# Sixteen written-out attention pairs, and the order of scores and maxima within a step

## The diff under test

The loop over pairs goes: all 16 pairs are written out on every engine, so semaphore values are constants, the offset `BASE` goes, and so do the extra increments of a carrier semaphore behind register waits (`wait_apart`). The slots of the ring are numbered through all pairs, and in each step the tile is made before the scores. A tile now reuses the slot of the scores of two steps before, and the scores the slot of the tile of one step before. The order of VectorE's and ScalarE's own instructions stays.

```diff
+        def score_slot(p, s):
+            return (2 * (STEPS * p + s) + 1) % RING
+        def tile_slot(p, s):
+            return (2 * (STEPS * p + s)) % RING
+        def lead_slot(m):
+            return 2 * (m - LEAD) % RING
...
         def drive(eng, body):
-            body((None, 0), False, True)
-            with eng.Fori(0, (PAIRS - 2) // 2) as it:
-                for u in (1, 2):
-                    body((it, u), True, True)
-            body((None, PAIRS - 1), True, False)
+            for n in range(PAIRS):
+                body(n, n > 0, n < PAIRS - 1)
...
-        def wait_apart(eng, semaphore, value):
-            eng.wait_ge(semaphore, value)
-            if not isinstance(value, int):
-                eng.sem_inc(carrier[eng.engine], 1)
...
             def score(p, s):
-                slot = 2 * s % RING
+                slot = score_slot(p, s)
...
-                if s == 0 and is_first(p):
-                    pe.wait_ge(reduced, BASE + LEAD - 2)
-                elif s == 0:
-                    pe.wait_ge(exp_done, at(p, STEPS))
-                elif s == 1:
-                    pe.wait_ge(reduced, at(p, STEPS, BASE + LEAD - 1))
-                elif p[0] is None and p[1] == PAIRS - 1 and s - 2 + LEAD >= STEPS:
+                if p == PAIRS - 1 and s - 1 + LEAD >= STEPS:
                     pe.wait_ge(exp_done, at(p, STEPS, s - 2))
                 else:
-                    pe.wait_ge(reduced, at(p, STEPS, BASE + s - 2 + LEAD + 1))
+                    pe.wait_ge(reduced, at(p, STEPS, s - 1 + LEAD + 1))
...
                     if s < STEPS:
-                        score(p, s)
                         if of_step := tile_of(p, s, prep):
                             q, m = of_step
-                            if s == 0:
-                                pe.wait_ge(reduced, at(p, STEPS, BASE + LEAD))
+                            if s < 2 and is_first(p):
+                                pe.wait_ge(reduced, LEAD - 1)
                             else:
-                                wait_apart(pe, exp_done, at(p, STEPS, s))
-                            tile(q, m, (2 * s + 1) % RING)
+                                pe.wait_ge(exp_done, at(p, STEPS, s - 1))
+                            tile(q, m, tile_slot(p, s))
+                        score(p, s)
...
             def reduce_tile(p, m, slot):
-                wait_apart(dve, tile_ready, at(p, STEPS, m + 1))
+                dve.wait_ge(tile_ready, at(p, STEPS, m + 1))
```

More of the change, by code:

```diff
@@ L48 @@
 RING = 3
-BASE = 1000
 PE_FIRST = 18
@@ L249, in build @@
         out_done = [sem(f"out_done{i}") for i in range(2)]
-        carrier = {e.engine: sem(f"carrier_{n}")
-                   for n, e in (("sp", nc.sync), ("act", nc.scalar), ("pe", nc.tensor), ("dve", nc.vector))}
         CONSTS = 7
@@ L258, in at @@
         def at(p, per, c=0):
-            r, n = p
-            return n * per + c if r is None else r * (2 * per) + (n * per + c)
+            return p * per + c
         def nxt(p, d):
-            return p[0], p[1] + d
+            return p + d
         def is_first(p):
-            return p[0] is None and p[1] == 0
+            return p == 0
         def row_of(p):
-            r, n = p
-            return n if r is None else r * 2 + n
+            return p
         def parity(p):
-            return p[1] % 2
+            return p % 2
+        def score_slot(p, s):
[4 more added lines that the diff above has]
+            return 2 * (m - LEAD) % RING
         def acc_of(p, c):
-            return (p[1] + c) % 2
+            return (p + c) % 2
         def drive(eng, body):
-            body((None, 0), False, True)
-            with eng.Fori(0, (PAIRS - 2) // 2) as it:
-                for u in (1, 2):
-                    body((it, u), True, True)
-            body((None, PAIRS - 1), True, False)
+            for n in range(PAIRS):
+                body(n, n > 0, n < PAIRS - 1)
         def steps_of(prep):
             return range(STEPS if prep else STEPS + TAIL)
-        def wait_apart(eng, semaphore, value):
-            eng.wait_ge(semaphore, value)
-            if not isinstance(value, int):
-                eng.sem_inc(carrier[eng.engine], 1)
         def misc_of(p, carry, prep):
@@ L390, in conv_to_sbuf @@
             def conv_to_sbuf(p):
-                wait_apart(sp, x2_ready, at(p, CHUNKS))
+                sp.wait_ge(x2_ready, at(p, CHUNKS))
                 sp.dma_start(conv_in, conv_dram[row_of(p)]).then_inc(conv_back, 16)
@@ L399, in parts_to_dram @@
                                                     (misc_taken, taken)]):
-                    wait_apart(sp, ready, value)
+                    sp.wait_ge(ready, value)
                     dst = parts_dram[lo:hi, :, t].rearrange("c s i n -> (c s) i n")
@@ L404, in parts_from_dram @@
             def parts_from_dram(p):
-                wait_apart(sp, parts_out, at(p, 96, 96))
-                if p[0] is not None or p[1] > 1:
-                    wait_apart(sp, scores_ready, at(nxt(p, -1), STEPS))
+                sp.wait_ge(parts_out, at(p, 96, 96))
+                if p > 1:
+                    sp.wait_ge(scores_ready, at(nxt(p, -1), STEPS))
                 for b in range(2):
@@ L417, in shifts @@
                 first, n = shift_first(c), SHIFT_BLOCKS[c] - shift_first(c)
-                wait_apart(sp, misc_taken, taken)
+                sp.wait_ge(misc_taken, taken)
                 for b in range(2):
@@ L421, in shifts @@
                     sp.dma_start(dst, shift[n * b:n * b + n, :, :]).then_inc(shift_out, 16)
-                wait_apart(sp, shift_out, at(p, 32 * CHUNKS, 32 * (c + 1)))
+                sp.wait_ge(shift_out, at(p, 32 * CHUNKS, 32 * (c + 1)))
                 for b in range(2):
@@ L428, in z_to_dram @@
             def z_to_dram(p, c, taken):
-                wait_apart(sp, misc_taken, taken)
+                sp.wait_ge(misc_taken, taken)
                 if c > 0 or not is_first(p):
-                    wait_apart(sp, z_in, at(p, 16 * CHUNKS, 16 * c))
+                    sp.wait_ge(z_in, at(p, 16 * CHUNKS, 16 * c))
                 sp.dma_start(z_dram, z_raw[0:128:32, :]).then_inc(z_out, 16)
             def z_from_dram(p, c):
-                wait_apart(sp, z_out, at(p, 16 * CHUNKS, 16 * (c + 1)))
+                sp.wait_ge(z_out, at(p, 16 * CHUNKS, 16 * (c + 1)))
                 sp.dma_start(z_in4[:, :, :], z_dram.rearrange("s (p k) -> p s k", k=4)).then_inc(z_in, 16)
             def inverse_to_dram(p, c):
-                wait_apart(sp, inverted, at(p, CHUNKS, c + 1))
+                sp.wait_ge(inverted, at(p, CHUNKS, c + 1))
                 if c > 0 or not is_first(p):
-                    wait_apart(sp, inv_in, at(p, 32 * CHUNKS, 32 * c))
+                    sp.wait_ge(inv_in, at(p, 32 * CHUNKS, 32 * c))
                 sp.dma_start(inv_dram.rearrange("b (p k) -> p b k", k=4), z_sum[:, :, :]).then_inc(inv_out, 16)
             def inverse_from_dram(p, c):
-                wait_apart(sp, inv_out, at(p, 16 * CHUNKS, 16 * (c + 1)))
+                sp.wait_ge(inv_out, at(p, 16 * CHUNKS, 16 * (c + 1)))
                 if c > 0 or not is_first(p):
-                    wait_apart(sp, scaled, at(p, CHUNKS, c))
+                    sp.wait_ge(scaled, at(p, CHUNKS, c))
                 for b in range(2):
@@ L453, in store @@
                 sl = slice(c * CW, (c + 1) * CW)
-                wait_apart(sp, chunk_done, at(p, CHUNKS, c + 1))
+                sp.wait_ge(chunk_done, at(p, CHUNKS, c + 1))
                 sp.dma_start(out[row_of(p), :, sl], xbuf[:, s, sl]).then_inc(out_done[s], 16)
@@ L459, in load @@
                 sl = slice(c * CW, (c + 1) * CW)
-                r, n = p
-                k = 16 * CHUNKS
-                wait_apart(sp, out_done[s], (n // 2) * k + 16 * (c + 1) if r is None else r * k + ((n // 2) * k + 16 * (c + 1)))
+                sp.wait_ge(out_done[s], 16 * CHUNKS * (p // 2) + 16 * (c + 1))
                 sp.dma_start(xbuf[:, s, sl], x[row_of(nxt(p, 2)), :, sl]).then_inc(x_in[s], 16)
@@ L471, in body @@
                         q, c = at_load
-                        if not (p[0] is None and q[1] + 2 >= PAIRS):
+                        if q + 2 < PAIRS:
                             load(q, c)
-                    if prep and s == X2_STEPS[-1] + 2 and not (p[0] is None and p[1] + 2 >= PAIRS):
+                    if prep and s == X2_STEPS[-1] + 2 and p + 2 < PAIRS:
                         conv_to_sbuf(nxt(p, 2))
@@ L493, in _ @@
             for g in range(len(GROUPS)):
-                parts_to_dram((None, 0), g, g + 1)
+                parts_to_dram(0, g, g + 1)
             sp.wait_ge(padded, 4)
-            parts_from_dram((None, 0))
+            parts_from_dram(0)
             sp.wait_ge(bn_ready, 2)
[L498 to L506, removed]
+            conv_to_sbuf(1)
+            shifts(0, 0, FIRST_TASKS)
+            drive(sp, body)
             for s in range(2):
```

(55 more changed lines are left out.)

## What the kernel has to compute

```python
def reference(x, ...):
    h = batch_norm(bin_conv3x3(x, w_a, 1), gamma_a, beta_a)
    h = batch_norm(bin_conv3x3(h, w_b, 1), gamma_b, beta_b)
    x = x + h
    xf = x.reshape(b, c, n)                       # n = 56 * 56
    q = einsum('oc,bcn->bon', Wq, xf) + bq[None, :, None]
    k = einsum('oc,bcn->bon', Wk, xf) + bk[None, :, None]
    v = einsum('oc,bcn->bon', Wv, xf) + bv[None, :, None]
    att = softmax(einsum('bcn,bcm->bnm', q, k), axis=-1)
    out = einsum('bcm,bnm->bcn', v, att).reshape(b, c, h, w)
    return gamma[0] * out + x
```

## Where the time went without the edit

| | |
|---|---|
| time, median of 3 runs | 4878.48 us (4871.59 to 4882.26) |
| profiled execution: time, span | 4872.55 us, 4870.2 us |
| busy share of the span | PE 97%, GpSimd 83%, VectorE 72%, ScalarE 62%, weight loads 30% |
| chain that ended last | PE 91%, ScalarE 4%, DMA 2%, VectorE 2%, issue 1% |
| PE in the stretch from 2000 to 4500 us | busy 2486.39 us at a granted clock of 1.00 |
| VectorE in the same stretch | busy 1867.05 us |
| L989, the last operation of a chunk (`result`) on VectorE | 112 times, mean 677 ns |

### Its profile

How to read it: one execution, slowest core, us unless ns; L and a number is a source line. 1 busy time by engine, 2 the same in 40 slices (tenths; PEclk the granted TensorE clock), 3 DMA queues, 4 the chain that set the end, 5 groups by cost and what they waited for, 6 DMA issues and landing times.

```text
span 4870.2 us, 99174 instructions
## 1 busy us (share of the span) xinstructions
PE 4738.3 (97%) x29928; PEld 1485.2 (30%) x29928; DVE 3500.1 (72%) x4081; ACT 2998.9 (62%) x3553; POOL 4031.3 (83%) x1922
## 2 busy tenths in 40 slices
PE   7878999999999999999999999999999999999999
PEld 5551223232232323223232323223232322323222
DVE  3559777777777777777777777777777777777772
ACT  8864666666666656666566656666566665666665
POOL 0005998999889888998889889998889998898997
PEclk9987999999999999999999999999999999999999
DMA  9650101010110101010110101011010101101000
GB/s 267 179 151 16 31 19 41 19 41 19 31 29 22 39 21 40 20 42 21 28 32 19 41 20 41 19 31 29 20 41 19 41 21 35 25 22 27 13 13 17
DMA packets 182517, 194.68 MB, mean 40 GB/s; under 512 B 96224, under 2 KB 171328, under 8 KB 179648
## 3 DMA queue, kind: packets, MB, share of 16 engines
q1 hardware_dynamic: 181952, 187.78, 15.5%
HBM read 110.64 MB, written 49.99 MB: 33 GB/s over the span
## 4 chain that ended last, share of the span: by engine, by line
PE 91%; ACT 4%; DMA 2%; DVE 2%; issue 1%; POOL 0%; SPq 0%; POOLq 0%; DVEq 0%; ACTq 0%
PE bank L670 51%; PE ring L656 17%; PE ring L633 11%; PE bank L623 7%; PE bank L605 2%; DMA xbuf<-in_x 2%; DVE maxes L952 1%; ACT qk L737 1%; ACT values L737 1%; ACT sums L737 1%; PE ring L566 1%; PE bank L611 1%; ACT big L743 1%; PE bank L597 1%; POOL sums L547 0%
## 5 line engine op out<-in xcount | busy, mean ns | idle before, releaser
L547 POOL TENSOR_TENSOR sums<-sums,big 128x896 f32<-128x896 f32 x1792 | 3782.0, 2110 | 288.2 <-POOL sums L547 220.0
L952 DVE TENSOR_REDUCE maxes<-ring 128x2 f32<-128x896 f32 x2800 | 3037.6, 1090 | 1112.7 <-PE ring L633 1097.2
L828 ACT ACTIVATE big<-ring 128x896 f32<-128x896 f32 (+1 forms) x2800 | 2567.5, 917 | 1722.5 <-PE ring L656 1652.0
L670 PE MATMUL bank<-big,values 128*64 128x448 f32 x11200 | 2727.5, 566 | 0.0
L656 PE MATMUL ring<-qk 51*128 51x448 bf16 x5600 | 1022.4, 362 | 20.8 <-issue 18.3
L633 PE MATMUL ring<-qk 48*128 48x448 bf16 x5600 | 1009.2, 357 | 21.8 <-DVE maxes L952 19.5
L656 PEld LDWEIGHTS ring<-qk 51*128 51x128 bf16 x5600 | 268.6, 93 | 1887.3 <-issue 1617.5
L670 PEld LDWEIGHTS bank<-big,values 128*64 128x64 f32 x11200 | 556.2, 135 | 793.2 <-issue 793.0
L547 POOL TENSOR_TENSOR sums<-big 128x896 f32<-128x896 f32 x112 | 233.4, 2084 | 210.3 <-ACT big L828 206.7
L633 PEld LDWEIGHTS ring<-qk 48*128 48x128 bf16 x5600 | 331.7, 93 | 109.3 <-DVE maxes L952 42.1
L623 PE MATMUL bank<-big,ones 128*32 128x448 f32 x3136 | 361.0, 544 | 0.0
(11 more groups left out here) (82 smaller groups left out, 1160.5 us busy)
## 6 DMA issues: line engine op xcount, KB each, us to landing
xbuf<-in_x SPq DMA_DIRECT2D x18, 1568.0 KB, 11.4
big<-inverse_rows SPq DMA_DIRECT2D x224, 112.0 KB, 2.9
out<-xbuf SPq DMA_DIRECT2D x112, 224.0 KB, 2.0
xbuf<-in_x SPq DMA_DIRECT2D x98, 224.0 KB, 2.5
conv_rows<-big SPq DMA_DIRECT2D x16, 784.0 KB, 5.6
big<-conv_rows SPq DMA_DIRECT2D x15, 784.0 KB, 5.3
qk<-part_rows SPq DMA_DIRECT2D x96, 98.0 KB
sums<-sums SPq DMA_DIRECT2D x22, 413.2 KB, 4.1
```

The lines of the kernel that those rows point to most:

```text
L547: nc.gpsimd.tensor_tensor(acc, sl[0] if n == 0 else acc, sl[-1], ALU.add).then_inc(pool_added, 1)
L670: m = nc.tensor.matmul(pv[CH * b:CH * b + CH, 0:CW], v[parity(p)][:, j, CH * b:CH * b + CH], probs[:, j, b, :], start=(j == 0), stop=(j == ...
L828: nc.scalar.activation(slot(j, rows), ring[2 * s % RING][0:rows, :, 0:CW], ACT.Exp).then_inc(exp_done, 1)
L952: nc.vector.tensor_reduce(maxes[0:rows, :, j, c], ring[slot][0:rows, :, 0:CW], AX, ALU.max).then_inc(reduced, 1)
```

## Expected

TensorE was taken to limit the attention loop at 1.39 us a step. VectorE stalls of 8.1 us per pair, about 127 us, less 21 us of loop edges, gave +106 us: 4985 us, range 4870 to 5070.

## Measured

Change in run time: +1.5%.

The changed kernel takes 4951.33 us (4947.31 to 4954.02), the kernel before 4876.4 us in the same comparison: a ratio of 1.0152, interval 1.0135 to 1.017. It is slower by 75 us where 106 us were forecast. That is 1.5%, clear of the spread of the runs but less than 2%. The profiled execution spans 4950.0 us.

The account below looks back on a forecast made before the run.

Parts of the forecast that it names:

- The slack of the steady step: Attention step, tile first: scores can start 1.54 us after the previous tile, are due at 1.59 us, leaving 0.05 us.
- a hop from VectorE to TensorE 0.05 us longer: Slow-side risk in the attention steps: an unmeasured 0.05 us more from VectorE to TensorE would stretch every step.
- The stall of one `scale` and one `result`: Neighbouring attention steps: scale at 0.684 and result at 0.677 us stall TensorE 0.33 + 0.38 us, 5.0 us per pair.
- 1.4 us in a pair for such work: Deduction from the stalls: about 1.4 us per pair where other TensorE work in the step hides the delay.
- The four operations on the query and key parts: VectorE operations in each pair, some 0.65 us each by estimate, claimed to stall TensorE 1.2 us per pair.
- The stall of `add_norm`: Attention steps: add_norm at 0.818 us stalls TensorE 0.47 us each, seven per pair, 3.3 us.
- the 127 us forecast for the order: All pairs, tile before scores: VectorE operations stall TensorE 8.1 us per pair, about 127 us in all.
- The loop: Loop edges: removing TensorE's idle, 18.3 us in six waits, gains about 21 us for seven turns; steps do not shorten.
- The rival that the slack is larger than read, with 4857 us,: Attention steps: VectorE's extra operations are absorbed and only the loop edges go, 4857 us; faster was given 0.2.

## Looking back

### Why the forecast of a slower kernel held, and where its terms were off

**The main cause.** Making the tile first puts the scores one step, not two, behind the reduction whose PSUM slot they reuse. What VectorE does between two reductions beyond its 0.30 us of idle time in a step, and some 0.05 us of slack, can then hold up TensorE. That costs 117 us: with all pairs written out the kernel took 4834.09 us with the scores first and 4951.33 us with the tile first. Writing the pairs out gains 39 us by itself (4873.45 to 4834.09 us), which hides a third of the loss.

Most of the 117 us is 7.5 us in each pair, 283.3 us in place of 275.8 us. Compared from the start of one step's scores to the next, the steps held up by `add_norm` (the residual of the next pair) are 4.7 us longer in an undisturbed pair, those held up by `scale` and `result` (which scale and finish a chunk) 2.0 us, and those behind the splitting of queries and keys 0.45 us; some 0.35 us lies in other steps. In two later pairs, of 286.4 and 284.9 us, the granted clock of TensorE also fell to 0.50, its 1.2 GHz level, for 6.8 and 3.4 us; just before, the scores had waited 1.64 us for a reduction behind a long `add_norm`, as they do in other pairs too.

**The slack of the steady step: right.** The forecast gave the steady step 0.05 us of slack, and feared that a hop from VectorE to TensorE 0.05 us longer would stretch every step. The undisturbed step stayed at 1.39 us, and late scores started 0.06 us after the end of their reduction (1571.04 us, against 1569.90 + 1.08). How thin that margin is, the loop with the tile first shows: there a reduction starts 0.52 us behind its tile, about every other step stalls by some 0.08 us, and the kernel takes 5080.41 us. With GpSimd's reads of the exponentials and the long `add_norm`, `scale` and `result` taken out, the tile-first kernel ran at 4833.64 us (one run), with 276.6 us for a pair. So the order by itself costs at most 0.8 us in a pair once these operations are short.

**The stall of one `scale` and one `result`: sized wrong.** The forecast charged 0.33 and 0.38 us, the listed 0.68 us less the idle time and the slack. The trace shows 0.17 and 0.19 us. The step that failed is the charge by listed duration: VectorE's records overlap when operations follow without a wait, `scale` starting at 1569.31 before the reduction of 1568.30 + 1.09 has ended, and the next reduction following 0.59 us after `scale`'s start, not 0.68 us. Two such overlaps of about 0.08 us halve the stall. In three of the seven chunks of a pair other TensorE work makes the step longer (2.28 or 2.48 us with the scores first) and the second delay does not appear; the forecast had taken off 1.4 us in a pair for such work. In all a pair loses 2.0 us to these two and not the 5.0 us charged. The four operations on the query and key parts, charged at 1.2 us, cost 0.45 us, at durations of 681 and 612 ns.

**The stall of `add_norm`: its cause was missed.** The forecast took 0.818 us for it, read that mean as a length, and charged 3.3 us in a pair; the pair loses 4.7 us to it. The mean is a mixture: with GpSimd writing ones, and reading no SBUF, each one takes about 0.667 us; in the changed kernel the mean is 1.193 us from 800 to 4500 us, single ones there up to 2.28 us. `add_norm` has two inputs in SBUF, and one that begins while GpSimd adds exponentials ends only after that addition: begun at 2452.33, ended at 2454.61, the addition ending at 2454.14. In the attention of the changed kernel 60 of 105 began more than 0.1 us before an addition's end, and each of them ended about 0.48 us after it; the other 45 began in its last 0.07 us and took 0.67 or 0.68 us. The Trainium skill, "SBUF — State Buffer", section "SBUF: two separate sides", says that VectorE and GpSimd share a port pair, which an operation holds to its end, and that a VectorE operation with two SBUF inputs needs it against a GpSimd operation that reads SBUF. The traces agree on both sides: up to 2.28 us beside additions that read SBUF, 0.667 us beside writes of ones alone. In the scores-first order the same waits are there (844 ns on the mean, written out) and are absorbed. With the tile first, taking GpSimd's reads away brought 4951.33 to 4884.72 us; 3.7 of the 7.5 us that a pair lost came back (283.3 to 279.6 us), and shortening the three operations gave 3.0 us more (276.6 us), against 275.8 us with the scores first.

**So the 127 us forecast for the order were near the 117 us measured partly by luck:** too much was charged for the short operations and too little for `add_norm`, and the two errors offset.

**The loop: half of what it gives back was seen.** The forecast counted only TensorE's idle time at the loop's edges, 21 us, and took from the first pair, which is written out, that a step in the loop is no longer. Writing out gained 39 us. The step that failed is the price of an edge. In the trace of the kernel before, the scores (L656) behind one edge (start, duration in us), and the stretch behind it (window, length, busy us of each engine, granted clock, DMA share and GB/s), are:

```profile
1795.03 0.56 PE L656 MATMUL ring<-qk 51*128 51x448 bf16 x2 [3.40 <-issue]
...
1797.58 0.56 PE L656 MATMUL ring<-qk 51*128 51x448 bf16 x2
...
1801.90 0.36 PE L656 MATMUL ring<-qk 51*128 51x448 bf16 x2
```

```profile
1794.10:1800.90 6.80, 5.87 (x20) 1.07 (x20) 2.19 (x2) 1.85 (x3) 2.01 (x2) 0.50 0.02 5
```

TensorE idles for 3.40 us, the granted clock is then 0.50, and the next steps take 2.55 us in place of 1.39 us. Compared from scores to scores with the written-out kernel with the scores first, which has a clock of 1.00 in these steps, the six edges in the trace (six, where the forecast scaled to seven) cost 18.7 us in the steps with the idle time and 12.5 us in the steps right behind them. The forecast priced the first part and missed the second. Some 12 us more lie in the pairs, 0.2 to 1.6 us in each; what causes them was not looked for. That makes 43 us from the first scores to the last, of which a later start of the attention and a longer end in the written-out kernel take back 4 us.

The 18 us missed here and the 10 us too much for the order are the difference between the +106 us of the forecast and the +78 us between these runs (4873.45 to 4951.33 us).

**The rival that the slack is larger than read, with 4857 us,** would have needed reductions that absorb a 0.68 us operation; they did not. Its other half, that the loop's end is worth something without the order, is what the scores-first kernel at 4834.09 us shows.

### What to carry to other kernels

When the order of two users of a ring is turned, as here, the slack goes from one releasing engine to the other: count, for each slot, how many steps lie between its release and its next use, and give the longer distance to the engine that has other work besides. A gain (39 us from writing out) can be bundled with a loss (117 us from the order); time the halves apart. Where a wait is to be removed, look at the granted clock and the steps behind it as well: here the idle time was 18.7 of the 31 us that the six edges cost. Where a mean duration is well above the shortest one of its group, look for what the long ones wait for before using the mean in a sum.

### What the runs showed of the hardware

- A VectorE operation with two SBUF inputs beside a GpSimd addition is delayed inside its own record: up to 2.28 us against 0.667 us, with no idle time shown before it, and it ends about 0.48 us after the addition. The next GpSimd addition is longer too, 2.33 us against 2.10 us. Beside GpSimd writes that read nothing, none took more than 0.685 us.
- Records of neighbouring VectorE operations overlap by about 0.08 us; a 0.68 us operation moved the next one's start by 0.59 us.
- With semaphore values computed from a loop's register, and the increments of a carrier behind them, a reduction started 0.52 us behind its tile in the loop with the tile first; with constants, in the changed kernel, 0.41 us. The two were not taken apart.
- At the six edges of the loop TensorE was idle for 2.7 to 3.4 us, and the granted clock was then 0.50 (1.2 GHz) for 3.4 or 6.8 us; the two matmuls of the scores took up to 0.56 us in place of 0.36 us.
